# In the steps without count making: gathered rows one place later, the preceding step's update sooner, the root product inside its own step

**Profile.** How to read it: one execution, slowest core, us unless ns; L and a number is a source line. 1 busy time by engine, 2 the same in 40 slices (tenths; PEclk the granted TensorE clock), 3 DMA queues, 4 the chain that set the end, 5 groups by cost and what they waited for, 6 DMA issues and landing times.

```text
span 2781.5 us, 71683 instructions
## 1 busy us (share of the span) xinstructions
PE 2288.5 (82%) x21578; PEld 1980.1 (71%) x21579; DVE 1437.2 (52%) x4965; ACT 534.9 (19%) x961; POOL 1696.8 (61%) x1810
## 2 busy tenths in 40 slices
PE   2488888888887899997999996887887777888786
PEld 2356666666676788886888885776777776877775
DVE  8588888888852333322333333444454444444443
ACT  1244444444420001100111111011111111101110
POOL 2024544544435777765777765777777777777774
PEclk8799999999999999998999997999989999899888
DMA  4334434434455776666776666555554554555453
GB/s 128 94 104 152 139 123 150 148 113 153 138 161 197 241 240 221 239 188 214 252 241 226 236 224 213 157 158 148 164 163 151 166 165 152 171 157 170 149 165 83
DMA packets 253824, 476.52 MB, mean 171 GB/s; under 512 B 126845, under 2 KB 191755, under 8 KB 247146
## 3 DMA queue, kind: packets, MB, share of 16 engines
q1 hardware_dynamic: 172506, 325.70, 34.1%
q0 software_dynamic: 68400, 142.83, 18.5%
q10 hardware_dynamic: 12768, 6.42, 0.8%
HBM read 384.85 MB, written 89.95 MB: 171 GB/s over the span
## 4 chain that ended last, share of the span: by engine, by line
PE 24%; issue 19%; POOL 19%; DVE 16%; DMA 14%; DVEq 6%; ACT 1%; POOLq 1%; SPq 1%; ACTq 0%
POOL rows_g L654 11%; PE ps_h L679 10%; POOL own L610 7%; DMA own<-parts_dram,idxg 6%; DMA rows_g<-table,idx 4%; DVE own L1416 3%; DVE own L1404 3%; DMA idx<-src_c 3%; PE ps_h L952 2%; PE ps_b L980 2%; PE ps_t L679 2%; PE ps_x L980 2%; DVEq L406 1%; DVE onehot L1460 1%; PE ps_x L679 1%
## 5 line engine op out<-in xcount | busy, mean ns | idle before, releaser
L610 POOL DMA_INDIRECT own<-parts_dram,idxg x816 | 791.2, 970 | 561.9 <-PE ps_h L679 302.3
L654 POOL DMA_INDIRECT rows_g<-table,idx x832 | 809.4, 973 | 265.9 <-issue 247.5
L679 PE MATMUL ps_h<-ring,tab 128*128 128x256 bf16 (+2 forms) x7497 | 923.2, 273 | 3.7 <-issue 1.5
L679 PEld LDWEIGHTS ps_h<-ring,tab 128*128 128x128 bf16 (+1 forms) x7497 | 716.6, 99 | 129.6 <-issue 14.0
L952 PE MATMUL ps_h<-onehot,tab 128*128 x2432 | 324.5, 295 | 72.2 <-issue 54.5
L952 PEld LDWEIGHTS ps_h<-onehot,tab 128*128 128x128 f32 x2432 | 305.9, 207 | 78.8 <-issue 77.6
L1179 ACT ACTIVATE tab<-rows_g 128x1024 f32<-128x1024 f32 x104 | 110.0, 1057 | 955.7 <-DVE rows_g L1665 939.5
L679 PE MATMUL ps_h<-onehot,own 128*128 128x128 bf16 x2448 | 191.8, 221 | 77.5 <-DMA own<-parts_dram,idxg 70.4
L1416 DVE TENSOR_SCALAR own<-iota,rows_g 128x392 bf16<-128x392 f16 x792 | 215.5, 327 | 58.0 <-issue 29.4
L679 PEld LDWEIGHTS ps_h<-onehot,own 128*128 128x128 bf16 x2448 | 162.3, 98 | 88.1 <-issue 45.0
L1640 DVE SCALAR_TENSOR_TENSOR onehot<-ps_t,con,dst_f 128x1024 f32 x152 | 194.2, 1278 | 9.5 <-issue 8.9
(11 more groups left out here) (199 smaller groups left out, 2397.8 us busy)
## 6 DMA issues: line engine op xcount, KB each, us to landing
ring<-adj_dram SPq DMA_DIRECT2D x32, 3136.0 KB
tab<-edge_t SPq DMA_DIRECT2D x104, 512.0 KB
tab<-dst_g SPq DMA_DIRECT2D x104, 512.0 KB
adj_dram<-ring SPq DMA_DIRECT2D x16, 3136.0 KB, 11.0
rows_g<-table,idx POOLq DMA_INDIRECT x832
own<-parts_dram,idxg POOLq DMA_INDIRECT x816
small<-xt_dram SPq DMA_DIRECT2D x48, 192.0 KB, 4.0
parts_dram<-tab SPq DMA_DIRECT2D x96, 96.0 KB
```

The costliest lines, as they stand in the source:

```text
L610: pool.indirect_dma_start(rows3[:, s.slot(i), :], None, parts_dram[s.layer % 2], bass.IndirectOffsetOnAxis(ap=idxg[:, s.odd, i:i + 1], axi ...
L654: pool.indirect_dma_start(rows_g[:, s, k, :], None, table, bass.IndirectOffsetOnAxis(ap=idx[:, s, k:k + 1], axis=0),).then_inc(gathered[s] ...
L679: return nc.tensor.matmul(at, lhs, rhs, start=start, stop=stop, skip_group_check=True)
```

**Starting point.**

| | before |
|---|---|
| median of 3 (lowest to highest), us | 2784.12 (2783.02 to 2787.86) |
| the profiled execution, us | 2783.33 |
| its span in the profile, us | 2781.5 |
| PE busy | 2288.5 us (82%) |
| POOL busy | 1696.8 us (61%) |
| DVE busy | 1437.2 us (52%) |
| L610, gathers of table rows, x816 | 791.2 us |
| 1100 to 1150 us: PE, POOL busy | 47.51, 36.16 us |
| 1250 to 1300 us: PE, POOL busy | 34.98, 24.41 us |

**Task.**

```python
# x: 6250 x 128, 106250 edges (src, dst) sorted by dst
h = relu(layernorm(x))
for i in range(3):                                  # graph layers
    xp  = relu(h @ lin_w[i].T + lin_b[i])
    agg = segment_sum(xp[src], dst) / max(cnt, 1)
    h2  = agg @ linl_w[i].T + linl_b[i] + h @ linr_w[i].T     # h @ linr_w: the root product
    if i != 2: h2 = layernorm(relu(h2), ln_g[i], ln_b[i])
    h = h2
x = x + h
# then a message stage: per edge a two-layer network of h[src], h[dst], edge_attr; mean by dst; update
```

**Modification.** In the steps without count making, group j of the gathered rows is summed after tile 7j + 13, and the last after the tiles of the loop, where it was after tile 7j + 6. `project`, `flip` and `feed` of the preceding step come after tiles 2, 22, 30 (in a layer's first step 3, 29, 38) where they came after 8, 24, 36. The root product leaves `project`: a step takes its own, after tile 44 (a layer's first step: after the loop), and ScalarE copies it out ahead of the sums. The first of the table's three parts is stored once it is made; before, all three were stored after the split.

```diff
+        ROOT_AT = 44
...
-                    sp.wait_ge(split, s.ended(LEAD))
-                    sp.sem_inc(passed, 1)
                     for part in range(3):
+                        if part == 0:
+                            sp.wait_ge(part_made, s.g + 1)
+                            sp.sem_inc(passed, 1)
+                        if part == 1:
+                            sp.wait_ge(split, s.ended(LEAD))
+                            sp.sem_inc(passed, 1)
                         sp.dma_start(part_rows(parts_dram[to], s.at, s.w, part), tiles(dsts(tab[to][:, part, :], s))) \
                             .then_inc(parts_out[to], 16)
...
-            def project(s):
+            def halves_of(s):
+                return [slice(h * P, (h + 1) * P) for h in range(s.w // P)]
+
+            def take_root(s):
 
                 l = s.layer
-                halves_of = [slice(h * P, (h + 1) * P) for h in range(s.w // P)]
                 pe.wait_ge(xin_in[s.par], s.turn())
                 pe.wait_ge(split, s.g + LEAD)
                 if l == 2:
                     pe.wait_ge(up_kept, s.u + 1)
-                for c in halves_of:
+                for c in halves_of(s):
                     mm(ps_root[:, c], xin[s.par][:, c], M[f"wr{l}"], True, False)
                     last = mm(ps_root[:, c], row_sum[:, :], R[f"wl_b{l}"], False, True)
                 last.then_inc(root_made, 1)
+
+            def project(s):
+
+                if s.makes:
+                    take_root(s)
                 pe.wait_ge(averaged, s.ended(LEAD))
-                for c in halves_of:
-                    last = mm(ps_proj[:, c], total[:, c], M[f"wl{l}"], True, True)
+                for c in halves_of(s):
+                    last = mm(ps_proj[:, c], total[:, c], M[f"wl{s.layer}"], True, True)
                 last.then_inc(projected, 1)
...
-                        if t in (8, 24, 36):
-                            {8: project, 24: flip, 36: feed}[t](s.prev)
-                        if s.near and t % 7 == 6 and t < 7 * GN:
-                            sum_near(s, t // 7)
+                        pieces = {3: project, 29: flip, 38: feed} if s.first else {2: project, 22: flip, 30: feed}
+                        if t in pieces:
+                            pieces[t](s.prev)
+                        if not s.first and t == ROOT_AT:
+                            take_root(s)
+                        if s.near and t % 7 == 6 and t > 7:
+                            sum_near(s, t // 7 - 1)
+                    if s.first:
+                        take_root(s)
+                    if s.near:
+                        sum_near(s, GN - 1)
...
                 elif s.prev:
+                    if not s.prev.makes:
+                        keep_root(s.prev)
                     collect(s.prev)
-                    keep_root(s.prev)
+                    if s.prev.makes:
+                        keep_root(s.prev)
...
+            keep_root(LAST)
             collect(LAST)
-            keep_root(LAST)
```

**After the run.** Run time went down by 0.7%.

The changed kernel takes 2765.09 us (median of 5, 2760.89 to 2772.10) where the kernel before, measured with it, takes 2785.14 us (2783.02 to 2789.58). The ratio is 0.993, with an interval of 0.991 to 0.995: about 20 us faster, more than twice the 9 us that were forecast, and outside the range. The profiled executions have spans of 2781.5 and 2759.1 us, 22.4 us apart.

The account below looks back on a forecast made before the run. The prediction took GpSimd's gathers to bound layers 1 and 2, with gains only once a layer: 5 us from later rows, 4 us at two boundaries, 1 us at layer 2's end; 10 us, taken as 9, giving 2775 us, range 2767 to 2781.

Parts of the forecast that it names:

- GpSimd sets the pace with no wait for TensorE: Layers 1 and 2: gather windows follow every 24.24 us without waiting for TensorE, so summing rows later can't shorten a step.
- Rows may land seven tiles later: Gathered rows in layers 1 and 2: TensorE runs closer behind GpSimd, each layer ending about 2.4 us sooner; two layers, 5 us.
- a way to a smaller gain: Gathers under the count matrix's load land late whatever the place, so the shift gives nothing: 2780 us; no separate chance given.
- The chain at a layer's end: From last sums to next gathers: product starts 1.7 us sooner; 4 us over two boundaries, 1 us at layer 2's end.
- the loss it expected: At a layer's end: some of the product's 1.7 us earlier start is lost with the transpose behind 26 narrow tiles; unsized.
- The half microsecond for the early store: At each layer boundary: storing the table's first part early gives about 0.5 us back, within the 2 us per boundary.
- The way to a slower time: TensorE stands before the sums' product and at step's end, exceeding slack by 0.3 us in 32 steps: about 2794 us; chance 0.05.

**Why the prediction was wrong.**

In what follows a window is one step's gathers, begun by GpSimd's copy of their indices, and the distance is the time from that copy to the next copy of a step's sums by ScalarE, where TensorE's next step starts.

The main cause of the measured 20 us is that TensorE follows GpSimd more closely, so that the layers end sooner: with the rows summed one group's place later, the way from the last window to the last sums fell by 4.2 and 4.4 us in the whole change, for which the prediction had 5 us together. Next comes the shorter chain at a layer's end, 6.9 us in all for which it had 5, and then a term that it put at nothing, GpSimd's own windows of gathers in layer 2, 4.0 us. Changed alone, the rows' place brought 10 us of time, and all the rest of the change alone 11 us.

**GpSimd sets the pace with no wait for TensorE; a step can't be shortened.** Right for layer 1: fifteen windows of gathers took 367.75 us before and 367.63 us after. This step failed for layer 2, where they took 371.07 and 367.09 us. GpSimd does wait for TensorE there: there are buffers for four groups of rows, and when TensorE gets its rows late it also frees a buffer late. Pauses between two gathers of layer 2, above the usual 0.30 us, came to 4.6 us before and 1.5 us after, which is 3.1 of the 4.0 us. The same goes for all eight profiled kernels: fifteen windows took 367.1 to 368.7 us where the pauses in them came to 0.9 to 2.9 us, and 370.4 to 371.1 us where they came to 4.3 to 5.8. With the rows' later place alone they came to 4.3 and 5.8 us in the two layers, and with all of the change but that place to 1.8 and 5.2 us. In layers 1 and 2 of the eight there are 39 pauses of more than 0.4 us; 19 end 0.81 us after TensorE has summed a group, 16 are in the same two windows of every kernel, and four, with the longest of before (2.48 us), have no releaser in the profile. How much of the 4.0 us would come again isn't shown, as each sum is from one profile.

**"Rows may land seven tiles later, 2.46 us, so TensorE ends each layer about 2.4 us sooner."** This step failed too: the mechanism held and the size was wrong. With the rows' place changed alone the kernel took 2774.57 us to 2784.51 us, and the ends of layers 1 and 2 came 3.9 and 4.5 us sooner behind their last windows (4.2 and 4.4 us in the whole change): 8.4 us for a term of 5. TensorE's tiles were the wrong clock for it. TensorE is held by rows that land late because the next step's count matrix is being loaded, and this happens at a fixed stretch of its step: in the kernel before, it waited for the third group of rows, which it reaches 9.3 us after the step's start when nothing holds it, or for the fourth at 12.5 us. With the later place alone it reaches the second group at 8.8 us and the third at 12.0 us. So at nearly the same moment of the step it now needs a group that GpSimd issued one group earlier, three gathers or 3.75 us, for 0.5 us of time given up: 3.75 - 0.5 = 3.25 us is what this would bring, and 3.4 and 3.0 us were measured as the fall of the mean distance in the two layers. That working was made after the result and fits the run with the place alone. In the whole change TensorE reaches the second group at 8.1 us already, for which it would give about 2.5 us, and 3.3 and 3.0 us were measured; so it is good to about a microsecond. The further 0.5 and 1.5 us at the very ends depend on how the last window happened to stand: before, the last steps began 11.7 and 12.6 us behind their windows, above their means of 10.3 and 11.2. With all of the change but the place, the ends came 1.5 and 1.6 us sooner too, though the mean distance hadn't fallen. So some 6.4 us of the 8.4 are the place's by the mean distance, and the rest is not.

That the load is what makes rows late was shown by halving it (reading 24 of the 49 source tiles): in the kernel before, the distance fell from 10.3 to 6.1 us and the time to 2778.1 us, with not one gather fewer. The prediction had this as a way to a smaller gain (2780 us): rows under the load land late whatever the place, so that the shift gives nothing. They did land late, and for that very reason the shift was worth a whole group's issue. The Trainium skill says in "DMA: Bandwidth & Descriptors", Queues, rings and completion order, that each DMA engine serves its queue rows in turn, a packet at a time. By that rule a gather's rows share the engines with the load for as long as it runs. The trace agrees so far as it goes: beside the load, rows were used 8.0 to 9.6 us on average after their last issue, in the kernel before beside half of it 6.0 to 6.4 us; in what order the engines served the packets it doesn't show.

**The chain at a layer's end, 2 us at each of two boundaries, and 1 us at the end.** The mechanism was right, the size somewhat small. From the last sums of a layer to the next layer's first window it went from 16.68 to 14.07 us after layer 1 and from 16.72 to 13.97 us after layer 0, and to the message stage from 17.99 to 16.49 us: 6.9 us where 5 were forecast. All of it is there as well when everything but the rows' place is changed (14.06, 13.96 and 16.48 us, 2773.49 us in all). The product of the sums started 1.76 us sooner, for which the prediction had 1.7, and the loss it expected where the transpose comes after 26 narrow tiles was small: from the copy of the sums to the end of the split, 12.9 us became 10.8. The half microsecond for the early store can't be confirmed by time: with all three parts stored after the split, as before, the changed kernel took 2765.16 us.

**The way to a slower time.** TensorE did stand before the product of the sums, but only once in layers 1 and 2, for 0.48 us. GpSimd's windows didn't get longer (367.63 and 367.09 us for fifteen), and nothing of this way is seen in the time.

**What the sum leaves.** The terms above make 8.6 + 6.9 + 4.0 us. The way from the last window of layer 0 to its last sums took 1.0 us more than before. Another 3.4 us of the profiles' 22.4 lie ahead of the last window of layer 0, where the change only stores the first part sooner. In the four profiles of kernels that do so this window began at 782.3 to 783.8 us, in the four of kernels that don't at 785.6 to 791.7 us. That would speak for the store; but the changed kernel without the early store, the one at 791.7 us in its slowest run of four, has the same median as the changed kernel, so the cause of these 3.4 us isn't shown. The message stage, which the change leaves alone, took from 1085.5 to 1093.5 us in the eight profiles.

**What to carry to other kernels.**

Where one engine follows another, price a shift in the leader's clock: look for the item that the follower waits for, at which moment of its step, and ask which item it would need at that same moment after the change. A group of three gathers was worth 3.75 us here, less the 0.5 us by which the follower reached its place sooner, though the follower passes a place in 2.5.

If the leader's pace can't be changed, work on what happens once per phase (the follower's distance at the last item, then the chain to the next phase's first) and count it for every phase. But look first whether the leader ever waits for the follower, for buffers above all: here it paused for 4.6 us in one layer before and for 1.5 us after the change.

A large load sent at the start of every step sets the follower's distance even where it is never itself waited for. Reading half as much brought 4.1 us of distance, moving the rows 3.0 to 3.4 us.

**What the runs showed of the hardware.**

A gather of 128 rows mostly took 0.95 us of GpSimd's time and 0.30 us to the next. In 19 of 39 longer pauses the next gather began 0.81 us after TensorE had ended a group's sums. From the end of a group's last issue to the use of its rows 8.0 to 9.6 us went by on average where the group was waited for under a load of 3136 KB that ran at up to 429 GB/s, 6.0 to 6.4 us under half of it in the kernel before, and 5.5 to 5.8 us in the changed one. With the load held back by 1.8 us the distance was 0.4 us longer, which is not clear of the scatter between profiles.
